# Four-head attention: projections for all heads at once, stacked keys by twelve transfers, masked queries

## The chip, the cores and the metric

The kernel runs on the 8 cores of one Trainium2 chip. Each core takes one image of the batch and works alone; no core waits for another. The metric is the device time of one execution, in microseconds (us), of the slowest core; lower is better.

## What is computed

Four layers follow each other on an image of 128 channels by 24 x 24 points (N = 576). The second, with four heads of 32 channels, is the one that the change touches:

```python
h = group_norm(x.reshape(B, C, N), norm_w, norm_b)          # 8 groups
q = einsum('oc,bcn->bon', q_w, h) + q_b                     # k and v alike
attn = softmax(einsum('bhcn,bhcm->bhnm', q, k) / sqrt(32))  # per head, N x N
out  = einsum('bhnm,bhcm->bhcn', attn, v)
x    = x + einsum('oc,bcn->bon', p_w, out) + p_b
```

The first layer is a small channel attention. The third is an attention with one head of 16 channels on the result. The fourth holds three 3 x 3 convolutions, an attention over points and one over channels. Everything is float32.

## The kernel before

Channels or points lie on the 128 partitions. PSUM is used as four pairs of banks, A to D; each product fills a pair and each reader drains it, and a plan written ahead says who uses which pair in which order. Points are cut into five chunks (`CHUNKS`, the last of 64) and into two halves of 288 (`HALVES`).

Products of float32 are slow on TensorE, and the one-pass type float32r rounds. So scores are made of split values: q and k are each written as a rounded high part and a low part, stacked on partitions (`q_stack`, `k_stack`: high, high, low against high, low, high; 96 rows), and one float32r product over the stack gives the score. A 97th row carries minus the row's maximum in `q_stack`, against a row of ones in `k_stack`, so that the exponential needs no bias. The maxima are made first, from products q x k with the queries on the partitions; they need only the rounded high parts.

The order of the four-head stage is the table `FOUR_HEADS`; every engine walks the same list and does its part of each step:

- `q h`, `k h`: PE projects one head, 96 columns of weights (the head's three times), 2 x 288 points. ScalarE (`head`, L585) evicts q with its bias into `q_stack`; for k it evicts twice, into `k_stack` and unrounded into `k_full`. `low h` (L797) is VectorE's low part of q; GpSimd makes the low part of k (L499).
- `max g h c`: PE makes the scores of 128 queries of half g, head h, chunk c (`top`); VectorE takes the negated row maximum (L804).
- `row g h`: PE turns the maxima into a row by an identity product; ScalarE copies it into row 96 of `q_stack` (L601).
- `st g j t`: PE makes the scores with the keys on the partitions, for heads 2t and 2t+1; ScalarE takes the exponential (L606).
- `sum g t i`: two chunks of exponentials are added, on GpSimd for t = 0 and on VectorE for t = 1 (L450). `den g` (L1159) sums them over keys, `pv g j` (L1141) multiplies with the values, `proj g` projects (L993); VectorE adds `x1` (L829). `vT` makes the transposed values. `qk p` (L1174, L1176) makes q and k of the third layer.

After the table comes the third layer's list (`_late_order`), whose first steps are value products `vT1 2 0`, then two maxima, then `vT1 2 1`, then the first row product and the first exponentials.

At the start, SP's queue issues x, waits for it, then one transfer with the later weights (columns from `CUT` on), and four with the convolution weights `conv_w`; ScalarE's queue issues the first layer's weights. ScalarE rounds the first two convolution weights (L570, L567) ahead of its first part of the four-head stage, and GpSimd makes `conv_l` (L490).

## Time and profile before

| | |
|---|---|
| median of 3 runs | 121.38 us (119.36 to 121.56) |
| the profiled execution | 119.27 us |
| its span, slowest core | 117.4 us |
| PE busy | 111.1 us, 95% of the span |
| VectorE, ScalarE, GpSimd busy | 77.3, 54.1, 55.2 us |
| granted TensorE clock | 1.000 on every core |

The span runs from a core's first to its last instruction; the execution's time has a little around it. Busy time is a sum over stages with different limits. A matmul that waits in the array's pipeline counts as busy. PE is the matmul engine (PEld its weight loads), DVE is VectorE, ACT ScalarE, POOL GpSimd, SP the engine that only issues transfers.

### The profile page before, as it was taken

Reading aid. Unit: us, or ns where it says so; the run is one execution under the profiler, and the core shown is the slowest. Engines: PE = TensorE matmul, PEld = TensorE weight load, DVE = VectorE, ACT = ScalarE, POOL = GpSimd, SP = SyncE. Lnnn points to the kernel's source line nnn. Section 1 sums busy time; section 2 is a strip of 40 time slices with the busy share of each in tenths; the row PEclk is TensorE's granted clock in tenths of the full one; section 3 lists DMA queues with packets and bytes.
Section 4 is the critical chain, followed back from the end, with each engine's and each line's share of the span. In section 5 each row is a group of like instructions: output and inputs, shape, how many; then the busy total and the mean of one; then the engine's idle time right before and its main releaser. Section 6 shows DMA issues by size and latency. Waiting matters only on the chain.

```text
span 117.4 us, 2095 instructions; the slowest of 8 cores (116.0 to 117.4 us)
## 1 busy us (share of the span) xinstructions
PE 111.1 (95%) x759; PEld 81.0 (69%) x759; DVE 77.3 (66%) x168; ACT 54.1 (46%) x114; POOL 55.2 (47%) x57
## 2 busy tenths in 40 slices
PE   6999999999999899999889999999999999999990
PEld 2475546565678546435566988999879998789980
DVE  6454576877978732455786636798984553698961
ACT  4213248697489795702227454034535336132410
POOL 8900073447204405800699500499999980142400
PEclk9999999999999999999999999999999999999999
DMA  2469991000000000000000000000000000000002
GB/s 48 159 196 299 224 369 55 6 3 0 0 0 0 3 0 6 0 0 6 0 0 0 0 0 6 0 0 0 3 6 0 0 0 0 0 0 8 0 0 100
DMA packets 1450, 4.39 MB, mean 37 GB/s; under 512 B 160, under 2 KB 672, under 8 KB 1440
## 3 DMA queue, kind: packets, MB, share of 16 engines
q1 hardware_dynamic: 1152, 3.95, 10.9%
q10 hardware_dynamic: 288, 0.31, 0.9%
q8 instruction: 6, 0.10, 0.3%
q14 instruction: 4, 0.03, 0.1%
HBM read 3.96 MB, written 0.29 MB: 36 GB/s over the span
## 4 chain that ended last, share of the span: by engine, by line
PE 89%; ACT 5%; DVE 2%; issue 1%; DVEq 0%
PE ps_A L993 14%; PE ps_B L993 12%; PE ps_D L1297 10%; PE ps_C L993 9%; PE ps_C L1236 9%; PE ps_C L1213 7%; PE ps_D L993 6%; PE ps_D L1236 4%; PE ps_C L1141 3%; PE ps_D L1141 2%; ACT probs L606 2%; PE ps_D L1159 1%; PE ps_C L1159 1%; PE ps_A L1304 1%; PE ps_B L1319 1%; ACT q_stack L601 1%
## 5 line engine op out<-in xcount | busy, mean ns | idle before, releaser
L1297 PE MATMUL ps_D<-vT,probs 128*128 128x129 f32 (+1 forms) x100 | 13.2, 278 | 0.0
L1297 PEld LDWEIGHTS ps_D<-vT,probs 128*128 128x128 f32 (+1 forms) x100 | 11.7, 180 | 0.5 <-issue 0.2
L450 POOL TENSOR_TENSOR pair_sums<-probs 128x576 f32<-128x576 f32 x4 | 5.7, 1419 | 12.7 <-ACT probs L606 12.6
L656 ACT ACTIVATE q_stack<-probs 128x312 fp32r<-128x312 f32 x8 | 3.7, 461 | 13.2 <-DVE probs L420 13.1
L993 PE MATMUL ps_B<-q_stack,k_stack 97*128 97x128 f32 (+5 forms) x52 | 8.4, 282 | 0.2 <-DVE nrm L804 0.2
L499 POOL TENSOR_TENSOR k_stack<-k_full,k_stack 32x576 fp32r<-32x576 f32 x4 | 5.6, 1391 | 5.7 <-ACT k_full L585 5.7
L993 PEld LDWEIGHTS ps_B<-q_stack,k_stack 97*128 97x128 f32 (+1 forms) x52 | 6.4, 180 | 2.5 <-ACT q_stack L619 1.0
L847 DVE TENSOR_REDUCE nrm<-ps_A 128x1 fp32r<-128x576 f32 (+1 forms) x7 | 5.3, 756 | 4.2 <-PE ps_A L993 4.2
L894 DVE TENSOR_TENSOR k_stack<-probs,q_stack 128x312 fp32r<-128x312 f32 x10 | 7.7, 783 | 0.4 <-ACT q_stack L656 0.3
L853 DVE RECIPROCAL rec<-ps_D 128x1 f32<-128x1 f32 (+1 forms) x10 | 1.7, 167 | 7.8 <-PE ps_D L1297 7.8
L625 ACT ACTIVATE probs<-ps_B 128x512 f32<-128x512 f32 (+1 forms) x8 | 4.3, 540 | 5.3 <-PE ps_B L993 5.3
L993 PE MATMUL ps_A<-k_stack,q_stack 96*128 96x288 f32 (+2 forms) x28 | 6.7, 320 | 0.0
L450 DVE TENSOR_TENSOR pair_sums<-probs 128x576 f32<-128x576 f32 x4 | 2.9, 757 | 5.4 <-ACT probs L606 5.4
L993 PE MATMUL ps_A<-ones 128*128 128x512 bf16 x15 | 5.5, 530 | 1.1 <-DVE minus_half L728 1.1
L804 DVE TENSOR_REDUCE nrm<-ps_A 128x1 fp32r<-128x576 f32 (+1 forms) x7 | 5.3, 752 | 1.7 <-PE ps_A L993 1.7
L523 POOL TENSOR_TENSOR wino_l<-conv_f,wino_h 128x384 fp32r<-128x384 f32 x6 | 6.0, 1007 | 0.4
L804 DVE TENSOR_REDUCE nrm<-ps_B 128x1 fp32r<-128x576 f32 (+1 forms) x7 | 5.3, 755 | 1.2 <-PE ps_B L993 1.2
L420 POOL TENSOR_TENSOR probs<-x_f 128x312 f32<-128x312 f32 x2 | 1.8, 908 | 8.7 <-DVE x_f L870 8.7
L993 PEld LDWEIGHTS ps_A<-k_stack,q_stack 96*128 96x128 f32 (+2 forms) x28 | 3.8, 172 | 1.7 <-issue 1.6
L481 POOL TENSOR_TENSOR rstd<-var_eps,minus_half 128x1 f32<-128x1 f32 x1 | 0.6, 567 | 9.4 <-DVE var_eps L774 9.4
L1236 PE MATMUL ps_C<-q_stack,wino_l 128*128 128x288 f32 x24 | 4.7, 298 | 0.0
L420 POOL TENSOR_TENSOR probs<-sam_f 128x312 f32<-128x312 f32 x2 | 2.0, 997 | 5.9 <-DVE sam_f L873 5.9
(296 smaller groups left out, 297.8 us busy)
## 6 DMA issues: line engine op xcount, KB each, us to landing
conv_f<-conv_w SPq DMA_DIRECT2D x4, 576.0 KB, 11.2
wts<-weights SPq DMA_DIRECT2D x1, 973.0 KB, 6.9
probs<-x SPq DMA_DIRECT2D x1, 288.0 KB, 3.9
wts<-weights ACTq DMA_DIRECT2D x1, 208.5 KB, 4.1
out<-probs SPq DMA_DIRECT2D x1, 156.0 KB, 1.8
out<-probs SPq DMA_DIRECT2D x1, 132.0 KB, 1.9
wts<-weights ACTq DMA_DIRECT2D x1, 96.5 KB, 4.2
```

What stands on the lines that cost most here:

```text
L450: engine.tensor_tensor(pair_sums[:, g, i, 2 * t:2 * t + 2, :], first, second, ALU.add)\
L499: g.tensor_tensor(lo, k_full[HD:2 * HD, step[1], :], lo.bitcast(F32), ALU.subtract)\
L523: g.tensor_tensor(wino_l[:, n, i], whole, wino_h[:, n, i].bitcast(F32), ALU.subtract)\
L625: s.activation(probs1[:, 0:NC - 1, at:at + wide], t.flat[:, 0:(NC - 1) * 128].rearrange("p (c n) -> p c n", c=NC - 1)[:, :, 0:wide], ACT.E ...
L804: v.tensor_reduce(nrm[0:rows, h, c:c + 1], t.ap[0:rows, :, 0:NH], AX.XY, ALU.max, negate=True)\
L847: v.tensor_reduce(nrm1[0:rows, c:c + 1], t.ap[0:rows, :, 0:NH], AX.XY, ALU.max, negate=True)\
L894: v.tensor_tensor(wino_in_l[n][i], wino_in[n][:, i], wino_in_h[n][i].bitcast(F32), ALU.subtract)\
L993: return mm(ap, lhsT, rhs, start=True, stop=True)
L1141: ins = mm(t.ap[h * HD:(h + 1) * HD, 0, 0:NH], vT[0:rows, j, h * HD:(h + 1) * HD], probs[0:rows, j, h, g * NH:(g + 1) * NH], start=product ...
L1213: ins = mm(part_of(t, part), (conv_l if kind == 1 else conv_h)[:, tap, :], pads["x3", "l" if kind == 2 else "h"][:, r0 + ky:r1 + ky, kx:kx ...
L1236: ins = mm(t.ap[:, use.index(i, 2) - 2, 0:NH], (wino_l if kind[0] == "l" else wino_h)[:, n, i, ky, :], (wino_in_l if kind[1] == "l" else w ...
L1297: ins = mm(pv_tile(n, c), probs1[:, j, at:at + wide], vT1[:, j, :], start=j == 0, stop=j == NC - 1)
```

## The change

Projections are made once for all heads: two pairs of products with 128 columns of weights instead of eight with 96. Their results have head h on partitions 32h to 32h + 31. The pieces of the stacks therefore have to change partitions:

- `k_stack` is filled by 12 transfers from SBUF to SBUF on SP's queue (three pieces of 32 x 576 for each head), from `k_hi` and `k_lo`, which VectorE makes (`keys`).
- `q_stack` is filled by copies: the high parts of heads 0 and 1 by ScalarE, those of heads 2 and 3 and all low parts by GpSimd.
- The maxima no longer use the stack. For each head a masked query `q_own` (zeros but for the head's 32 rows) is multiplied with `k_hi` over all 128 rows. `q_own` lies where `wino_l` lies later, `k_full` is gone.
- Two rows (96 and 97) carry the maxima of two heads, with ones or zeros against them, so a `row` step serves two heads.
- The later weights come in four transfers; of the tripled q and k weights only each head's first third is read, in pieces of 32 columns. ScalarE and PE wait for all four.
- `vT` is five steps spread over the order. Its last chunk and the last chunk of the exponentials are padded with zeros, so that `pv` and `den` run over 128 rows.
- `x1` is added by an identity product in PE's `project`, and ScalarE instead of VectorE evicts x2. Both qk steps of the third layer now stand ahead of both `proj`, and in `_late_order` the two maxima ahead of `vT1 2 0`.
- Of the eight pair sums three go to GpSimd (`sum`) and five to VectorE (`add`). Small constants move behind the last maximum. A warming product stands before each of the first six maxima.

The core of the diff:

```diff
+q A, k B, max 0 0 2 D, max 0 0 1 C, max 0 0 0 B, max 0 1 2 D, max 0 1 1 C, max 0 1 0 B, vT 1 D, vT 0 D,
...
+        def stack_piece(queue, h, i):
+            rows, src = [(0, k_hi), (2, k_hi), (1, k_lo)][i]
+            queue.dma_start(k_stack[rows * HD:(rows + 1) * HD, h, :].bitcast(F32), src[h * HD:(h + 1) * HD, :].bitcast(F32))\
+                .then_inc(stacked[h][i], 16)
...
-            sp.dma_start(wts[:, CUT:], weights[:, CUT:]).then_inc(rest_loaded, 16)
+            sp.dma_start(wts[:, CUT:NATURAL[0]], weights[:, CUT:NATURAL[0]]).then_inc(rest_loaded, 16)
+            for at in NATURAL:
+                first = weights[:, at:at + HEADS * SH].rearrange("p (h r) -> p h r", h=HEADS)[:, :, 0:HD]
+                sp.dma_start(wts[:, at:at + C].rearrange("p (h r) -> p h r", h=HEADS), first).then_inc(rest_loaded, 16)
+            sp.dma_start(wts[:, COLS["vT"][0]:], weights[:, COLS["vT"][0]:]).then_inc(rest_loaded, 16)
             for n in range(4):
                 sp.dma_start(conv_f[:, n], conv_w[n]).then_inc(conv_loaded[n], 16)
+            sp.wait_ge(k_hi_ready, 2)
+            for h in (0, 1):
+                for i in (0, 1):
+                    stack_piece(sp, h, i)
+            wait_drained(sp, ("k",))
+            for h in (0, 1):
+                stack_piece(sp, h, 2)
+            for i in (0, 1, 2):
+                for h in (2, 3):
+                    stack_piece(sp, h, i)
...
+                    pool.wait_ge(q_hi_ready, 1)
+                    pool.wait_ge(q_full_ready, 1)
+                    for h in range(HEADS):
+                        own = slice(h * HD, (h + 1) * HD)
+                        g.tensor_tensor(q_stack[2 * HD:SH, h, :], q_full[own], q_hi[own].bitcast(F32), ALU.subtract)\
+                            .then_inc(q_lo_ready, 1)
+                    for h in (2, 3):
+                        for r in range(2):
+                            g.tensor_copy(q_stack[r * HD:(r + 1) * HD, h, :], q_hi[h * HD:(h + 1) * HD].bitcast(F32))\
+                                .then_inc(q_copied[h], 1)
...
+            for two in range(2):
+                s.activation(k_stack[SH:SL, two:HEADS:2, :], w("ident")[SH:SL, SH + two:SH + two + 1].unsqueeze(2)
+                             .broadcast_to([2, 2, N]), ACT.Copy).then_inc(ones_rows_ready, 1)
...
+            def queries():
+                act.wait_ge(bias_ready, HEADS)
+                act.wait_ge(q_own_clear, 1)
+                t = wait_full(act, ("q",))
...
+                own(0, q_own_ready)
+                for dst, done in ((q_hi, q_hi_ready), (q_full, q_full_ready)):
+                    s.activation(apart(dst), t.ap[:, :, 0:NH], ACT.Identity, bias=qk_bias[:, 0:1]).then_inc(done, 1)
+                own(1, q_own_ready)
+                act.wait_ge(q_hi_ready, 1)
+                copies(0)
+                own(2, q_own_ready)
+                own(3, t.drained)
+                copies(1)
...
+            for h in range(HEADS):
+                v.tensor_copy(qk_bias[h * HD:(h + 1) * HD, :], wts[0:HD, at + h:at + 2 * HEADS:HEADS])\
+                    .then_inc(bias_ready, 1)
...
             def project(g):
                 t = take(pe, ("proj", g))
+                wait_drained(pe, ("x1",))
+                mm(t.flat[:, 0:NH], w("ident"), x1[:, g, :], start=True, stop=False)
                 wait_drained(pe, ("acc", g))
-                one(t.flat[:, 0:NH], w("pT"), att[:, g * NH:(g + 1) * NH]).then_inc(t.full, 1)
+                mm(t.flat[:, 0:NH], w("pT"), att[:, g * NH:(g + 1) * NH], start=False, stop=True).then_inc(t.full, 1)
```

How the order moves. First TensorE where the stage begins, before the change (`hn,wts` is a projection, `k_stack,q_stack` a maximum's product):

```order
L993 MATMUL ps_A<-hn,wts 96x288 x2
L993 MATMUL ps_B<-hn,wts 96x288 x2
L993 MATMUL ps_C<-hn,wts 96x288 x2
L993 MATMUL ps_D<-k_stack,q_stack 128x288 x2
L993 MATMUL ps_A<-hn,wts 96x288 x2
L993 MATMUL ps_B<-k_stack,q_stack 128x288 x2
L993 MATMUL ps_D<-hn,wts 96x288 x2
L993 MATMUL ps_C<-k_stack,q_stack 128x288 x2
```

The same place after it (`qk_parts,wino_l` is a maximum's product of masked query and `k_hi`, `ones` a warming product):

```order
L1068 MATMUL ps_A<-hn,wts 128x288 x2
L1068 MATMUL ps_B<-hn,wts 128x288 x2
L1068 MATMUL ps_D<-ones 128x512
L1068 MATMUL ps_D<-qk_parts,wino_l 128x288 x2
L1068 MATMUL ps_C<-ones 128x512
L1068 MATMUL ps_C<-qk_parts,wino_l 128x288 x2
L1068 MATMUL ps_B<-ones 128x512
L1068 MATMUL ps_B<-qk_parts,wino_l 128x288 x2
```

Projections no longer stand between the maxima; both end before the first one.

ScalarE at the same place, before (evictions of q and k, then rows and values):

```order
L585 ACTIVATE q_stack<-ps_A,wts 96x576
L585 ACTIVATE k_stack<-ps_B,wts 96x576
L585 ACTIVATE k_full<-ps_B,wts 32x576
L585 ACTIVATE q_stack<-ps_C,wts 96x576
L585 ACTIVATE q_stack<-ps_A,wts 96x576
L585 ACTIVATE k_stack<-ps_D,wts 96x576
```

And after (`wino_l` is `q_own`, the first `qk_parts` is `q_hi`, `pair_sums` is `q_full`):

```order
L642 ACTIVATE qk_parts<-ps_A,qk_bias 128x576
L642 ACTIVATE pair_sums<-ps_A,qk_bias 128x576
L632 ACTIVATE wino_l<-ps_A,qk_bias 32x576
L637 ACTIVATE q_stack<-qk_parts 32x576 x2
L632 ACTIVATE wino_l<-ps_A,qk_bias 32x576 x2
L637 ACTIVATE q_stack<-qk_parts 32x576 x2
L663 ACTIVATE q_stack<-ps_B 2x2x384
L652 ACTIVATE vT<-ps_D 128x512
L655 ACTIVATE vT<-ps_D 64x128
L669 ACTIVATE probs<-ps_B 128x2x288
```

All of ScalarE's work on q now stands in one block ahead of the first row and the first exponential; the first `own`, not shown, stands just ahead of it.

## Rows read from the trace of the kernel before

**Rows 1.** The page's first line: the spans of the cores.

```profile
span 117.4 us, 2095 instructions; the slowest of 8 cores (116.0 to 117.4 us)
```

**Rows 2.** The page's chain of work that ended last, by engine.

```profile
PE 89%; ACT 5%; DVE 2%; issue 1%; DVEq 0%
```

**Rows 3.** Busy time by stretch: PE, PEld, DVE, ACT, POOL (instructions), clock, DMA share, GB/s.

```profile
33.20:50.20 17.00, 16.37 (x142) 9.98 (x140) 9.83 (x14) 13.95 (x26) 6.83 (x5) 1.00 0.00 1
```

**Rows 4.** Timeline, TensorE's products: start us, us, engine, line, out<-in, shapes, count.

```profile
39.46 0.53 PE L993 MATMUL ps_D<-q_stack,k_stack 97*128 97x288 f32 x2 [0.43 <-ACT q_stack L601]
39.83 0.45 PE L993 MATMUL ps_C<-q_stack,k_stack 97*128 97x288 f32 x2
40.12 0.43 PE L993 MATMUL ps_B<-k_stack,q_stack 96*128 96x288 f32 x2
```

**Rows 5.** Timeline: the events at which the stage is cut.

```profile
20.80 0.76 DVE L804 TENSOR_REDUCE nrm<-ps_D 128x1 fp32r<-128x576 f32 x1 [0.71 <-PE ps_D L993]
...
33.21 0.65 ACT L606 ACTIVATE probs<-ps_D 64x576 f32<-64x576 f32 x1
...
60.65 0.22 PE L993 MATMUL ps_B<-ident_r,nrm 128*1 128x128 f32 x1
```

**Rows 6.** The chain of work in order of time: start us, us, what (with weight loads).

```profile
18.37 0.97 PE ps_B L993 x4
...
30.80 1.52 PE ps_C L993 x10
...
49.22 1.73 PE ps_C L1159 x24
...
53.16 0.68 PE ps_C L1174 x2
53.84 0.48 PE ps_C L1176 x2
...
54.81 1.11 PE ps_D L1141 x16
```

**Rows 7.** Timeline, VectorE and GpSimd behind the group norm.

```profile
16.06 2.63 POOL L490 TENSOR_TENSOR conv_l<-conv_f,conv_h 128x1152 fp32r<-128x1152 f32 x1
...
16.96 0.57 DVE L785 TENSOR_SCALAR hn<-ps_D,gscale,goff 128x288 f32<-128x288 f32 x1
17.45 1.27 DVE L788 TENSOR_SCALAR bn_var_eps<-wts 128x2 f32<-128x2 f32 x1
18.63 0.15 DVE L789 TENSOR_TENSOR qk_lo_b<-wts 128x1 f32<-128x1 f32 x1
```

**Rows 8.** Timeline, the first layer: GpSimd's clear, and ScalarE before vexp.

```profile
3.97 2.01 POOL L477 MEMSET k_stack<- 1x2304 f32 x1
...
9.21 0.31 ACT L558 ACTIVATE vexp<-ps_B,ngmax 32x64 f32<-32x64 f32 x1 [3.03 <-DVE ngmax L752]
```

**Rows 9.** Groups by shape in the four-head stage: busy us, mean ns, idle before.

```profile
L585 ACT ACTIVATE q_stack<-ps_A,wts 96x576 fp32r<-96x576 f32 x2 | 1.5, 737 | 0.4 <-PE ps_A L993 0.3
...
L499 POOL TENSOR_TENSOR k_stack<-k_full,k_stack 32x576 fp32r<-32x576 f32 x4 | 5.6, 1391 | 5.7 <-ACT k_full L585 5.7
```

**Rows 10.** DMA: queues (packets, MB, share of 16 engines); issues (KB, us to landing); issuing times.

```profile
q1 hardware_dynamic: 1152, 3.95, 10.9%
q10 hardware_dynamic: 288, 0.31, 0.9%
...
out<-probs SPq DMA_DIRECT2D x1, 156.0 KB, 1.8
...
5.08 3.19 SPq L461 DMA_DIRECT2D conv_f<-conv_w  x4
```

**Rows 11.** Timeline, ScalarE's wait for the second transfer of conv_w.

```profile
16.45 0.94 ACT L567 ACTIVATE wino_h<-conv_f 128x384 fp32r<-128x384 f32 x2 [1.44 <-DMA conv_f<-conv_w]
```

**Rows 12.** Timeline, two maxima on VectorE, the second ready in line.

```profile
29.32 0.76 DVE L804 TENSOR_REDUCE nrm<-ps_A 128x1 fp32r<-128x576 f32 x1 [0.44 <-PE ps_A L993]
30.00 0.75 DVE L804 TENSOR_REDUCE nrm<-ps_B 64x1 fp32r<-64x576 f32 x1
```

More of the change, by code:

```diff
@@ L58 @@
 WINO_IMAGES = ("x3", "sam", "cam")
-SH, SL = 3 * HD, 3 * HD + 1
+SH, SL = 3 * HD, 3 * HD + 2
+PIECES = 3
 SH1, SZ1, SL1 = 4 * MID, 96, 97
@@ L332, in program @@
         whole = lambda t: t[:].rearrange("p h n -> p (h n)")
+        q_hi, k_hi, k_lo = (qk_parts[:, i] for i in range(3))
+        q_own = wino_l[:].rearrange("p n i y o -> p (n i y o)")[:, 0:HEADS * N].rearrange("p (h n) -> p h n", h=HEADS)
         sums = pair_sums[:].rearrange("p g i h n -> p (g i h n)")
@@ L338, in program @@
                                 for part in range(2))
+        q_full = sums[:, 3 * HEADS * NH + 2 * NH:]
         m2, even, odd = (sums[:, i * NH:(i + 1) * NH] for i in range(3))
         wino_f = [t.rearrange("p (i y o) -> p i y o", i=3, y=KSIZE) for t in
-                  (sums[:, 3 * NH:3 * NH + TAPS * C],
-                   *(whole(k_full)[:, i * TAPS * C:(i + 1) * TAPS * C] for i in range(2)))]
+                  (sums[:, 3 * NH + i * TAPS * C:3 * NH + (i + 1) * TAPS * C] for i in range(3))]
         warm_lhsT = ones[:].bitcast(BF16)[:, 0:128]
@@ L1105, in row @@
                     c_at, rows = CHUNKS[c]
-                    wait_drained(pe, ("max", g, h, c))
-                    ins = one(t.ap[0:1, h % 2, c_at - at:c_at - at + rows], nrm[0:rows, h, c:c + 1],
+                    for h in (2 * two, 2 * two + 1):
+                        wait_drained(pe, ("max", g, h, c))
+                    ins = one(t.ap[0:2, 0, c_at - at:c_at - at + rows], nrm[0:rows, 2 * two:2 * two + 2, c],
                               ident_r[0:rows, 0:rows])
@@ L1182, in _ @@
             for step in four_head_order:
-                if step[0] not in ("low", "sum"):
-                    {"q": lambda h: head("q", h), "k": lambda h: head("k", h), "max": top, "vT": values, "row": row,
+                if step[0] not in ("q", "sum", "add"):
+                    {"k": queries_keys, "max": top, "vT": values, "row": row,
                      "st": scores, "pv": weighted, "den": denominators, "proj": project, "qk": qk}[step[0]](*step[1:])
```

214 lines of the change are left out of this document (115 added, 99 removed).

## The prediction, written before the result

> **What bounds the kernel now.** Start with the spans: the eight cores lie within 1.4 us, so it is not one core's accident, and the slowest, 117.4 us, is read from here on [rows 1]. The profiled execution took 119.27 us, 1.9 us more than that span; it is 1.7% under the median of 121.38 and beside the lowest run, 119.36. All sums below are made against 119.27.
>
> The chain that ended last is 89% TensorE [rows 2], which sounds like an engine at its limit. The stages say otherwise. In the middle of the four-head stage PE counts as busy for 16.37 of 17.0 us [rows 3], yet a matmul record includes its fill: when the next is ready, pairs of 288 columns start under 0.3 us apart, while a pair that had to wait takes 0.53 us until its reader can start [rows 4]. So PE there is partly waiting in disguise. I therefore cut the stage at the events that hand over: the first row maximum on VectorE at 20.80, the first exponential on ScalarE at 33.2, the last one's end at 50.2 (the bounds of the stretch in [rows 3]), and the first row product of the next block at 60.65 [rows 5]. What comes behind it, 56.7 us, keeps its instructions and sizes, but that its first value products now stand behind its first two maxima (part D).
>
> **Part A, up to the first maximum.** PE now projects eight times (q and k of each head), each pair of 288-column f32 products 0.97 us behind the one before [rows 6]. The change projects twice; 6 x 0.97 = 5.8 us of PE work go. The two that stay end where the first two did, at about 19.35. What can start later is VectorE: it first makes four small bias copies, SBUF to SBUF, right after hn. Today's first operation in that place takes 1.27 us for two elements a partition: it begins at 17.45 and ends at 18.72, just as GpSimd's conv_l, begun at 16.06, ends at 18.69 [rows 7]. I take it that the copies wait for it too: 18.72 plus three of 0.15, so 19.15. Then two key evictions of 0.57 (the hn row), to 20.3, a warming product, which I put at a pair's 0.25, and a fresh pair of 0.53: first maximum at **21.1**, 0.3 later than now. The Trainium skill (SBUF — State Buffer, Who interferes with whom) says that VectorE's copies and scalar operations between SBUF operands and any GpSimd instruction exclude each other for a whole instruction, the first to start winning; by the rule the first maximum comes at 21.1, with the copies free of it at 20.9. The trace's 1.27 us agrees.
>
> Ahead of that I cost three edits at nothing. Two ScalarE writes of one-rows (1152 columns each) lie in its 3.03 us of idle time before vexp: by twice the 0.74 us of 576 columns they take 3.0 us at most [rows 8, 9]. The two clears on GpSimd (2.01 us each by the clear of 2304 columns) end near 8.2, long before conv_l. If either cover failed, the price would be the rest beyond it [rows 8].
>
> The weights are the third: one transfer of 973 KB becomes four, without 256 KB, but with 1024 pieces of 128 bytes. Two rows bound a piece: 288 packets of 0.31 MB took 0.9% of 16 engines' 117.4 us, 59 ns each; 1152 of 3.95 MB took 10.9%, 178 ns each for 3.4 KB, so 7 ns by bytes [rows 10]. With 64 pieces per engine that is 0.4 to 3.8 us, against 0.4 us for the same bytes in the old form and 0.8 us saved by the 16 KB that each engine no longer moves: -0.8 to +2.5 us on what is queued behind, the conv_w transfers. ScalarE waits for the second of them until 16.45 and then evicts x1 (0.94 + 0.74, to 18.2) [rows 9, 11]; since the bias copies hold its first query until 19.15, it has 0.9 us of slack. I take +0.5 (nearer the bytes, since most packets seen are larger) and so nothing; the upper end costs 1.6 us. The Trainium skill (DMA: Bandwidth & Descriptors, Specifications) puts line rate at pieces of 512 bytes or more and a read-modify-write below; that pushes toward the upper end, and no row here decides.
>
> **Part B, to the first exponential (now 12.4 us).** Today VectorE alternates maxima with the low parts of q, and waits for PE, which is projecting. In the new order ten maxima stand before the first st, with only cheap products between (a masked query is 128 rows deep; I cost a pair by its columns, as 96 and 97 rows show). Maxima ready in line start 0.68 us apart [rows 12]: 21.1 + 6.8 = **27.9**. ScalarE has its own path. From 19.15: own 0, q_hi, q_full, own 1 at 0.74 [rows 9], two copies, own 2 and own 3, two copies: six of 0.74, and four that read SBUF and not PSUM at 0.65 (the first exponential's time), 7.0 together, to 26.2. A row of 2 x 384 columns lies between 0.74 and 0.74 x 768/576 = 0.99; with 0.85 it is 27.0, and the values' 640 columns, 0.85 too, give 27.9 as well. Both meet, so B ends at 27.9, 5.3 us earlier than now.
>
> The stacks: keys by 12 transfers on SP's queue, issued behind the four conv_w. Four issues took 3.19 us, 0.80 each, with data in flight, and the shortest landing is 1.8 us [rows 10]. By these, from 20.3, six (heads 0 and 1) have landed at 26.9 at the latest, twelve at 31.7; an issue of no cost would have all there by 22.9 (the low part of k, 0.8 later than its high part). The first st needs six at 27.0; the first st of heads 2 and 3 comes after 15 maxima, 31.3. Nothing behind them on SP but the output. GpSimd: q_full at 21.4, four low parts of 1.39 to 27.0 (heads 0 and 1 by 24.2), then four copies for heads 2 and 3, each 0.50 (a quarter of a clear of 2304 columns) to 1.39 (two inputs): 29.0 to 32.6. I take 0.95, the middle: 30.8. The transfers' upper end is 0.4 us late, the copies' 1.3 us [rows 8, 9]; I take neither.
>
> **Part C, the exponentials (now 17.0 us).** In this stretch ScalarE now runs 26 operations (20 exponentials, 6 rows) in 13.95 us, 0.54 each, and idles 3.05 [rows 3]. Twenty and three larger rows are 10.8 + 1.8 = 12.6. The other ten maxima interleave (6.8 us, and VectorE has little else), PE has 30 pairs of 0.29, five pv of 0.55 and rows: some 12. Two engines at over 80% and four banks handed round: I take 2.0 us of idle, 14.6, to **42.5**. Lower end 12.6, upper 17.0 (nothing gained). The pair sums, five on VectorE and three on GpSimd (four each now), fall behind the maxima and under the exponentials.
>
> **Part D, to the next block (now 60.65 - 50.2 = 10.45 us).** PE starts den 1.0 us before the last exponential ends, as now, at 41.5. Its list: two den of 1.73, five pv of 1.11 / 2 = 0.55 (now three stand there), eight f32 products between 0.48 and 0.68, say 0.55 (six now; the two more are the identity products that replace VectorE's additions of x1) [rows 6]: 10.6, to 52.1. The two maxima 0.8, then all five value products, 1.5, of which two are done beforehand now: first row product at **54.4**. VectorE's second normalise follows den 1 while PE still has three products that don't need it, and the evictions of x2, now ScalarE's, are covered by the two maxima.
>
> Sum: A and B -5.3, C -2.4, D +1.45 (11.9 against 10.45): 60.65 becomes 54.4, -6.25. 119.27 - 6.25 = **113.0 us**.
>
> **Rivals.** (1) Likeliest: as summed, 111 to 115: 0.58. (2) C keeps its 17.0, since stalls of one bank pass to the next engine in order (0.43 us before the pair at 39.46 in [rows 4] is such a one): +2.4, 115.4, with late copies on GpSimd 116.7: 0.20. For it: PE's order is fixed. Against: ScalarE has less before it. (3) No idle in C: -2.0, 111.0, down to 110.6: 0.06. (4) Small pieces at their upper end: +1.6, 114.6: 0.05. (5) TensorE's clock. It is granted at 1.00 throughout now, 2.4 GHz [rows 3]. Between 20.3 and 27.9 the new order leaves PE about ten pairs, six fillers and the values, 2.9 + 1.4 + 1.5 = 5.8 of 7.6 us. Should it fall to 1.2 GHz there, 11.6 us are needed: +4.0 at least, and more if it stays into C, 117 to 120: 0.06. (6) Slower than before: the 12 transfers land one after another. At 1.9 us each (the output's landing) the last is there at 43.1 instead of 31.3: +11.8, 124.8. It decides from (31.3 + 6.25 - 20.3) / 12 = 1.44 us each. Against: four conv_w issues were let in 0.8 us apart while data flowed: 0.05. That the change does less than it says is case 2.
>
> **Numbers.** Faster or slower means 2% beyond 121.38's level, about what a measurement here can tell from no change. Cases 1 to 4 are faster, 5 about the same, 6 slower: 0.89, 0.06, 0.05. The range holds 1 to 4 and reaches into 5: **110.6 to 117.4**; case 1's own is 111 to 115.
>
> **What would show it.** Bias copies that end with conv_l; first maximum at 21.1; first exponential at 27.9; last exponential's end at 42.5; first row product of the next block at 54.4; and 56.7 us behind it. A wait of PE for a DMA at the first st, a granted clock under 1.00, or idle time on ScalarE over 3 us between the exponentials would refute B, B or C.

## The result, and the profile after

| | before | after |
|---|---|---|
| median, runs in turn on one chip (4 each) | 120.37 us (119.29 to 121.56) | 113.72 us (113.48 to 114.10) |
| ratio, with its interval | | 0.953 (0.949 to 0.958) |
| the profiled execution | 119.27 us | 113.85 us |
| its span, slowest core | 117.4 us | 112.1 us |
| PE, VectorE, ScalarE, GpSimd busy | 111.1, 77.3, 54.1, 55.2 us | 103.9, 77.3, 54.8, 59.0 us |

The forecast was 113.0 us, between 110.6 and 117.4; the kernel became faster by 4.7%. Some executions are 2 us or more longer, mostly because one or two cores fall behind the others (in the two of them that were traced, from the first layer on); the ratios leave them out, so a median can lie higher than its ratio tells.

The page now names core 1 as the slowest; the rows of before were those of core 5. So I read both. First the cores, then the busy time by stretch on core 5, where the exponentials now run (it answers to [rows 3]), and on core 1 around its first maxima:

```profile
core 1: 112.1 us, clock 0.985
...
core 5: 111.5 us, clock 0.998
```

```profile
28.00:43.50 15.50, 14.78 (x122) 9.55 (x124) 11.27 (x19) 13.48 (x23) 6.92 (x7) 1.00 0.03 7
```

```profile
19.00:21.00 2.00, 0.41 (x3) 0.39 (x3) 1.85 (x6) 1.41 (x3) 0.00 (x0) 1.00 0.07 27
21.00:22.00 1.00, 1.00 (x7) 0.80 (x7) 1.00 (x3) 0.97 (x2) 0.30 (x1) 0.91 0.30 74
22.00:25.00 3.00, 3.00 (x11) 2.18 (x11) 2.69 (x5) 2.90 (x5) 2.85 (x3) 0.50 0.44 104
25.00:26.00 1.00, 1.00 (x9) 1.00 (x8) 0.83 (x2) 0.95 (x3) 1.00 (x1) 0.88 0.48 115
```

The timeline of core 5 at the events that cut the stage (the rows answer to [rows 5, 7]):

```profile
15.87 1.06 DVE L855 TENSOR_SCALAR hn<-ps_D,gscale,goff 128x288 f32<-128x288 f32 x2
15.88 2.62 POOL L522 TENSOR_TENSOR conv_l<-conv_f,conv_h 128x1152 fp32r<-128x1152 f32 x1 [0.50 <-ACT conv_h L613]
...
16.84 2.25 DVE L861 COPY qk_bias<-wts 32x2 f32<-32x2 f32 x4
...
20.84 0.75 DVE L886 TENSOR_REDUCE nrm<-ps_D 128x1 fp32r<-128x576 f32 x1
...
28.13 0.65 ACT L669 ACTIVATE probs<-ps_B 128x576 f32<-128x576 f32 x1 [0.16 <-PE ps_B L1068]
...
43.21 0.64 ACT L669 ACTIVATE probs<-ps_A 64x576 f32<-64x576 f32 x1
...
54.65 0.22 PE L1068 MATMUL ps_B<-ident_r,nrm 128*1 128x128 f32 x1
```

The first exponential came 5.1 us earlier (33.21 to 28.13), the exponentials take 15.7 us instead of 17.0 (28.13 to 43.21 + 0.64), and the way from their end to the next block's first row product takes 10.8 instead of 10.45. That is -5.1 - 1.3 + 0.35 = -6.0 at the last of these events. Behind it lie 56.8 us as before.

Of these 6.0 us, 0.6 are not the change's. Core 5 was the slowest core before because it came to hn late, at 16.47, and in this execution it came there at 15.87; in the mean of the eight cores hn starts at 15.6 us before and at 15.8 after. From hn to the first exponential it was 16.75 us on every core before, and is 12.26 on core 5 now. So from hn on core 5 gained 5.4 us. The row of before, core 5:

```profile
16.47 1.06 DVE L785 TENSOR_SCALAR hn<-ps_D,gscale,goff 128x288 f32<-128x288 f32 x2
```

The cores on which the bias copies took 1.83 us (11.86 from hn) gained 5.8, and core 1 gained 4.6, for it needs 13.04 us there. The same places on core 1:

```profile
16.34 2.62 POOL L522 TENSOR_TENSOR conv_l<-conv_f,conv_h 128x1152 fp32r<-128x1152 f32 x1 [1.11 <-ACT conv_h L613]
...
16.69 2.86 DVE L861 COPY qk_bias<-wts 32x2 f32<-32x2 f32 x4
...
21.30 0.75 DVE L886 TENSOR_REDUCE nrm<-ps_D 128x1 fp32r<-128x576 f32 x1
```

And TensorE's wait in that stretch, from the list of waits of core 1:

```profile
PE ps_D L1068 <- DVE qk_parts L875: 2.0, 1, 2.0
```

Read them together: conv_l starts late, the four copies finish only behind it, TensorE stands idle for 2.0 us, and from 21 us on its granted clock leaves 1.00 for 0.50, the 1.2 GHz level; it is back at 1.00 at 26 us. This core's first exponential comes at 28.75, 0.6 behind core 5's: 0.46 of it stand already at the first maximum, and only 0.16 come behind it (7.45 us from there to the first exponential, for 7.29), so the low clock itself cost little here.

### The profile page after: what moved, and what is told of

Read it like the earlier page. It is cut to its first block, busy times and chain, and to the rows that moved or that the text cites. A ratio compares the mean times of both kernels' runs of the same rounds, so it can differ in the third digit from the quotient of the medians.

```text
span 112.1 us, 2070 instructions; the slowest of 8 cores (110.8 to 112.1 us)
## 1 busy us (share of the span) xinstructions
PE 103.9 (93%) x735; PEld 79.4 (71%) x735; DVE 77.3 (69%) x171; ACT 54.8 (49%) x112; POOL 59.0 (53%) x61
## 4 chain that ended last, share of the span: by engine, by line
PE 82%; DVE 5%; ACT 4%; DMA 4%; issue 2%; POOL 1%; DVEq 0%; POOLq 0%
PE ps_D L1382 11%; PE ps_B L1068 10%; PE ps_C L1321 9%; PE ps_A L1068 9%; PE ps_C L1298 7%; PE ps_D L1068 7%; PE ps_C L1068 6%; PE ps_D L1321 4%; DMA wts<-weights 4%; PE ps_C L1224 3%; PE ps_B L1224 2%; DVE qk_bias L861 2%; PE ps_C L1242 1%; PE ps_A L1389 1%; PE ps_B L1404 1%
## 5 line engine op out<-in xcount | busy, mean ns | idle before, releaser
L1382 PE MATMUL ps_D<-vT,probs 128*128 128x129 f32 (+1 forms) x100 | 13.2, 278 | 0.0
L723 ACT ACTIVATE q_stack<-probs 128x312 fp32r<-128x312 f32 x8 | 3.7, 461 | 13.2 <-DVE probs L433 13.1
L459 POOL TENSOR_TENSOR pair_sums<-probs 128x576 f32<-128x576 f32 x3 | 4.7, 1583 | 8.6 <-ACT probs L669 8.6
L924 DVE TENSOR_REDUCE nrm<-ps_A 128x1 fp32r<-128x576 f32 (+1 forms) x7 | 5.3, 755 | 4.2 <-PE ps_A L1068 4.2
L532 POOL TENSOR_TENSOR q_stack<-pair_sums,qk_parts 32x576 fp32r<-32x576 f32 x4 | 5.6, 1402 | 3.0 <-ACT pair_sums L642 2.7
L1068 PEld LDWEIGHTS ps_B<-q_stack,k_stack 97*128 97x128 f32 (+3 forms) x50 | 6.0, 177 | 1.2 <-ACT q_stack L686 1.0
L563 POOL TENSOR_TENSOR wino_l<-pair_sums,wino_h 128x384 fp32r<-128x384 f32 x6 | 6.7, 1134 | 0.0
L557 POOL TENSOR_TENSOR wino_h<-pair_sums,conv_f 128x384 fp32r<-128x384 f32 x6 | 6.5, 1078 | 0.2
L558 POOL TENSOR_TENSOR pair_sums<-pair_sums,conv_f 128x384 f32<-128x384 f32 x6 | 6.3, 1047 | 0.0
L459 DVE TENSOR_TENSOR pair_sums<-probs 128x576 f32<-128x576 f32 x5 | 3.7, 777 | 3.6 <-ACT probs L669 3.6
L669 ACT ACTIVATE probs<-ps_D 128x576 f32<-128x576 f32 x7 | 4.5, 650 | 0.9 <-PE ps_D L1068 0.8
L1321 PE MATMUL ps_C<-q_stack,wino_h 128*128 128x288 f32 x24 | 4.7, 304 | 0.0
```

Of the source, the lines that this page charges most:

```text
L459: engine.tensor_tensor(pair_sums[:, g, i, 2 * t:2 * t + 2, :], first, second, ALU.add)\
L532: g.tensor_tensor(q_stack[2 * HD:SH, h, :], q_full[own], q_hi[own].bitcast(F32), ALU.subtract)\
L557: g.tensor_tensor(wino_h[:, n, i], both, g1, op).then_inc(wino_mid_hi[n], 1)
L558: g.tensor_tensor(wino_f[n][:, i], both, g1, op).then_inc(wino_f_ready[n], 1)
L563: g.tensor_tensor(wino_l[:, n, i], whole, wino_h[:, n, i].bitcast(F32), ALU.subtract)\
L924: v.tensor_reduce(nrm1[0:rows, c:c + 1], t.ap[0:rows, :, 0:NH], AX.XY, ALU.max, negate=True)\
```

## The experiments

The variants are the changed kernel with one edit each. They were timed beside the kernel before on three chips, each with its own before (119.1 to 119.4 us). Since the cores start the stage up to 1 us apart, I also measured three distances in the traces that do not depend on this start: from hn's first instruction to the first exponential, from there to the start of the last exponential, and from there to the next block's first row product. Within one kernel they agree to about 0.1 us between cores: the first one on cores where the bias copies took 1.83 us or were moved (on one core of the run with the copies moved it is 11.68), the last one on cores where TensorE's granted clock stayed at 1.00. In the kernel before they agree within 0.03 us on all eight cores.

| kernel | hn to first exp | first to last exp | last exp to row | ratio to before |
|---|---|---|---|---|
| kernel before | 16.75 | 16.32 | 11.11 | 1 |
| changed kernel | 11.86 | 15.08 | 11.44 | 0.954 |
| bias copies early | 11.15 | 15.08 | 11.44 | 0.948 |
| weights packed | 11.87 | 15.08 | 11.44 | 0.955 |
| six dummy projections | 14.95 | 15.09 | 11.44 | 0.981 |
| own rows first | 11.44 | 15.15 | 11.44 | 0.953 |
| values first | 11.86 | 15.08 | 11.24 | 0.954 |
| x1 on VectorE | 11.86 | 15.09 | 11.97 | 0.971 |
| x1 on VectorE, fillers | 11.86 | 15.08 | 11.95 | 0.962 |
| values together | 12.23 | 15.07 | 11.45 | 0.957 |
| half maxima | 11.50 | 14.83 | 11.44 | |
| small exponentials | 11.86 | 15.43 | 11.25 | |
| four edits together | 10.87 | 15.07 | 11.25 | 0.946 |

The changed kernel itself, again, beside the first three variants:

> The changed kernel itself, once more, as the level for the experiments beside it on the same chip. Expected 113.5 us, 0.95 of the kernel before. What it is to show besides: whether the transfers of conv_w land late on every core again and whether a granted clock under 1.00 appears between 20 and 26 us.

113.56 us, ratio 0.9541 (0.9525 to 0.9556). In its trace conv_h, the first reader of conv_w, starts at 12.5 to 14.9 us, so conv_w lands late on most cores again. The bias copies took 2.29 us at most, and no core's granted clock fell between 22 and 26 us: the fall on core 1 above is not in every execution.

**Do six projections less bring part B?** My sum put 5.8 us of TensorE's work there. The run puts six pairs of such products back, in place of the warming products ahead of the first six maxima, with nothing of their evictions:

```diff
-                    warm(t.ap[:, 0], FILL["max"])
+                    for half in range(2):
+                        one(t.ap[:, half, 0:NH], w("qT")[:, 0:C], hn[:, half, :])
```

> In place of the warming product before each of the first six maxima stands a pair of f32 products of the removed projection's size, whose result the maximum's product overwrites. Theory A (the first stage was paced by PE's projections): each of the six adds 0.97 - 0.25 us to PE, which then needs about 1.25 us per maximum against VectorE's 0.68, so the first exponential comes 3 us later, about 31, and the time rises by 2.5 to 3.5 us. Rival B (ScalarE's evictions paced it, and pace it now): the first exponential moves by less than 1 us and the time by less than 1 us.

117.07 us, ratio 0.981 (0.976 to 0.985). The first exponential comes 3.1 us later and everything behind it keeps its distances. The timeline of TensorE (core 5) has a maximum only every 1.24 us (19.72, 20.96, 22.20):

```profile
19.72 0.64 PE L1068 MATMUL ps_D<-qk_parts,wino_l 128*128 128x288 f32 x2
20.20 1.13 PE L1068 MATMUL ps_C<-hn,wts 128*128 128x288 f32 x4
20.96 0.64 PE L1068 MATMUL ps_C<-qk_parts,wino_l 128*128 128x288 f32 x2
21.44 1.14 PE L1068 MATMUL ps_B<-hn,wts 128*128 128x288 f32 x4
22.20 0.64 PE L1068 MATMUL ps_B<-qk_parts,wino_l 128*128 128x288 f32 x2
```

So the fewer projections carry 3.1 of the 4.9 us by which the distance from hn fell (16.75 to 11.86). The other 1.8 belong to what this run leaves as the change has it, among it the evictions of eight projections; that was not taken apart.

**The bias copies.** Four copies of two elements stand behind hn on VectorE. The run moves them ahead of the last statistics, when GpSimd is idle:

```diff
+            dve.wait_ge(rest_loaded, 4 * 16)
+            at = COLS["q_b"][0]
+            for h in range(HEADS):
+                v.tensor_copy(qk_bias[h * HD:(h + 1) * HD, :], wts[0:HD, at + h:at + 2 * HEADS:HEADS])\
+                    .then_inc(bias_ready, 1)
...
-            at = COLS["q_b"][0]
-            for h in range(HEADS):
-                v.tensor_copy(qk_bias[h * HD:(h + 1) * HD, :], wts[0:HD, at + h:at + 2 * HEADS:HEADS])\
-                    .then_inc(bias_ready, 1)
```

> Only the four bias copies on VectorE are moved: from behind hn to the idle time before the group's mean comes back. Theory A (the copies wait for GpSimd's conv_l, and with it for conv_w's landing): the 1.8 to 2.9 us that they now take fall to 0.7, the first maximum comes 0.7 us earlier on a core where conv_w was early and up to 1.3 us where it was late, PE no longer sits idle for 2 us before it, and the time falls by 0.5 to 1.3 us, to 112.2 to 113.0. Rival B (the copies wait for nothing, the first maximum is set by ScalarE and the key evictions): under 0.2 us.

112.71 us, ratio 0.9476 (0.9455 to 0.9497): 0.85 us less than the changed kernel beside it. The copies' row in the timeline of core 5, where nothing of GpSimd runs beside them:

```profile
14.16 0.72 DVE L846 COPY qk_bias<-wts 32x2 f32<-32x2 f32 x4
```

0.72 us instead of 1.83 to 2.86, in all eight cores. This is the wait that part A foretold. From hn on it was worth 0.71 us on cores whose copies took 1.83 (11.15 for 11.86), and up to 1 us more where conv_l is late. Ahead of hn 0.13 us of it are lost again (7.68 us from ngmax to hn for 7.55), since the copies now hold up the statistics. Only 0.3 of the 0.7 us are won at the first maximum, where VectorE now waits 1.46 us for the key projection; 0.4 to 0.5 come behind it, since ScalarE's block on q starts earlier too. On one core ScalarE's rounding of conv_w, which landed late, now ends only after hn and holds up that block, and the distance is 11.68. The Trainium skill (SBUF — State Buffer, Who interferes with whom) says that a VectorE copy in its two-port mode and a GpSimd instruction exclude each other for a whole instruction. The rows agree: on core 5 of the changed kernel the first of the four copies is recorded from 16.84 to 18.52, conv_l ends at 18.50 and the last copy at 19.09.

**The small pieces of the weights.** The run stores the q and k weights packed, so that one transfer of whole rows takes the place of four:

```diff
-            sp.dma_start(wts[:, CUT:NATURAL[0]], weights[:, CUT:NATURAL[0]]).then_inc(rest_loaded, 16)
-            for at in NATURAL:
...
-            sp.dma_start(wts[:, COLS["vT"][0]:], weights[:, COLS["vT"][0]:]).then_inc(rest_loaded, 16)
+            sp.dma_start(wts[:, CUT:], weights[:, CUT:]).then_inc(rest_loaded, 16)
```

> The host lays the q and k weights out without the tripling, so that the later weights come in one transfer of the same bytes and in no piece under 5 KB. Theory A (1024 pieces of 128 bytes hold conv_w back): ScalarE's rounding of the first conv_w starts 1.5 to 3 us earlier on most cores than in the changed kernel, conv_l too, and the time falls by 0.3 to 1.0 us through the bias copies. Rival B (pieces cost no more than their bytes): rounding starts within 0.3 us of the changed kernel's, the time within 0.2 us.

Ratio 0.9554 (0.9523 to 0.9585), against 0.9541: no difference. Yet conv_h starts at 12.2 us in the mean of the cores (11.2 to 13.2), and at 14.1 in the changed kernel (12.4 to 15.0); in the kernel before it was 12.4 (10.3 to 14.3). SP's queue shows where most of this comes from, first on core 5 of the changed kernel, then on core 5 of this run:

```profile
4.70 0.33 SPq L474 DMA_DIRECT2D wts<-weights  x1
5.07 1.02 SPq L477 DMA_DIRECT2D wts<-weights  x2
6.13 0.50 SPq L478 DMA_DIRECT2D wts<-weights  x1
6.68 3.29 SPq L480 DMA_DIRECT2D conv_f<-conv_w  x4
```

```profile
4.49 0.33 SPq L474 DMA_DIRECT2D wts<-weights  x1
4.87 2.27 SPq L476 DMA_DIRECT2D conv_f<-conv_w  x4
```

Three transfers more are issued ahead of conv_w, at some 0.5 us each, so the first conv_w is issued at 6.4 us instead of 4.9 in the mean (4.7 in the kernel before). From this issue to conv_h it takes 7.7 us in the changed kernel, 7.3 in this run and 7.7 in the kernel before, with single cores between 5.9 and 9.1. So 1.5 of the 1.9 us are the issuing of three more transfers, and 0.4 at most are left for the size of the pieces; the run changes both together, and no run here has the small pieces alone. The Trainium skill (DMA: Bandwidth & Descriptors, Specifications) expects pieces under 512 bytes to be slow; these 0.4 us do not tell.

The delay mostly costs nothing, because conv_l waits for GpSimd's rstd too. Where conv_h is last of all, as on core 1 above, it acts through the copies: those took 1.82 to 1.84 us on every core of this run, but 2.25, 2.68 and 2.86 on three cores of the changed kernel.

**ScalarE's order.** In the changed kernel TensorE waits for ScalarE to give bank A back, core 5:

```profile
24.94 0.50 PE L1068 MATMUL ps_A<-qk_parts,wino_l 128*128 128x288 f32 x2 [0.59 <-ACT wino_l L632]
```

The run evicts heads 2 and 3 ahead of the copies:

```diff
                 own(1, q_own_ready)
-                act.wait_ge(q_hi_ready, 1)
-                copies(0)
                 own(2, q_own_ready)
                 own(3, t.drained)
+                act.wait_ge(q_hi_ready, 1)
+                copies(0)
                 copies(1)
```

> Against the changed kernel, ScalarE evicts its own rows of heads 2 and 3 ahead of the four copies (two of q's rows, two of k's) that only the two-part products want. Bank A then comes free two copies earlier. In the changed kernel maximum 7 starts 1.31 us after maximum 6 (24.17, 25.48), where maxima in line start 0.68 apart, so 0.6 us are in it. Theory A (this wait is on the path of the first stage): the maxima behind the seventh move up by 0.3 to 0.6 us, the first exponential by as much, and the time is 0.3 to 0.6 us under the changed kernel's level (113.56 beside before's 119.18), so near 113.1, ratio to before 0.949. Theory B (ScalarE's own list or the rows' products set the first exponential): maximum 7 is earlier, but the first exponential stays within 0.2 us of 27.5 to 28.2, and the ratio stays at 0.954.

That product comes at 23.95 on core 5 here, and the first exponential 0.42 us earlier by its distance, so in the trace A holds. The ratio, 0.9525 (0.9497 to 0.9553), cannot tell it from nothing. I had summed ScalarE's block but not set it against bank A. With this wait gone, the first st waits 0.2 us for GpSimd's piece of `q_stack`, so GpSimd comes next on this path.

**The spread of the values.**

```diff
-max 0 1 0 B, vT 1 D, vT 0 D,
-max 0 2 0 A, vT 3 D, max 0 3 2 C, row 0 0 B, vT 2 D, max 0 3 0 A, vT 4 D, max 0 2 2 C, st 0 0 0 B,
+max 0 1 0 B, vT 1 D, vT 0 D, vT 3 D, vT 2 D, vT 4 D,
+max 0 2 0 A, max 0 3 2 C, row 0 0 B, max 0 3 0 A, max 0 2 2 C, st 0 0 0 B,
```

> Undoes one part of the change alone: the five value products of the stage stand together again behind the first six maxima, and are not spread among the maxima and rows. Theory A: their 1.2 to 1.5 us of TensorE work hold up maxima 7 to 10, and the first exponential comes 0.5 to 0.9 us later, ratio to before 0.958 to 0.961. Theory B: they fall into the wait of TensorE before maximum 7 (1.31 us between maxima 6 and 7 where 0.68 is usual), and cost nothing: ratio 0.954.

Ratio 0.9572 (0.9541 to 0.9604); the first exponential 0.37 us later. That is between both theories: the first value products fill the wait for bank A, and 0.37 us are left. The edit also brings three warming products more, as these stand ahead of each early maximum that does not follow a value product, so 0.37 is an upper bound for the spread itself.

**The next block's first maxima.** TensorE waits there for ScalarE's eviction of x2 (waits of the changed kernel, core 5):

```profile
PE ps_B L1068 <- ACT x L674: 0.5, 1, 0.5
```

```diff
-    order = [m[0], m[1], ("vT1", 2, 0), ("vT1", 2, 1), r[0], s[0], m[2], r[1], s[1], m[3], r[2], p[0], s[2], m[4], r[3],
+    order = [("vT1", 2, 0), m[0], m[1], ("vT1", 2, 1), r[0], s[0], m[2], r[1], s[1], m[3], r[2], p[0], s[2], m[4], r[3],
```

> Against the changed kernel, one value product of the next block stands ahead of that block's first two maxima, as it did before the change. In the changed kernel TensorE waits 0.5 us for ScalarE's eviction of x2 before the first of these maxima. Theory A: the product (about 0.25 to 0.31 us) fits into this wait, and the first row product comes 0.25 to 0.5 us earlier, ratio to before 0.950 to 0.952 against 0.954. Theory B: value products need the same x2 eviction, or their own normalise, as late as the maxima do; then nothing is gained, ratio 0.954.

Ratio 0.9542 (0.9516 to 0.9568). The row product came 0.20 us earlier in all cores, less than the least that A asked for, and the time did not show it: VectorE's last q_stack then holds TensorE for 0.28 us ahead of the value product.

**The identity product.** I had put it at +1.1 us of TensorE's list. The run takes it away and lets VectorE add x1 again:

```diff
-                mm(t.flat[:, 0:NH], w("ident"), x1[:, g, :], start=True, stop=False)
-                mm(t.flat[:, 0:NH], w("pT"), att[:, g * NH:(g + 1) * NH], start=False, stop=True).then_inc(t.full, 1)
+                one(t.flat[:, 0:NH], w("pT"), att[:, g * NH:(g + 1) * NH]).then_inc(t.full, 1)
...
+                v.tensor_tensor(x2[:, g * NH:(g + 1) * NH], t.flat[:, 0:NH], x1[:, g, :], ALU.add)\
+                    .then_inc(t.drained, 1)
```

> Undoes one part of the change alone: VectorE adds x1 while it evicts the projection, as before, and the two identity products and ScalarE's eviction of x2 are gone. Theory A (my sum: between the last exponential and the next block TensorE's list sets the time): two f32 products of 0.48 us go, and the first row product of the next block comes 0.7 to 1.0 us earlier, ratio to before 0.946 to 0.948. Theory B: the end of the stage is set by VectorE's chain behind the last pv (normalise, addition, each between two products), and taking the identity products away gives 0 to 0.3 us back or even costs up to 0.3: ratio 0.952 to 0.957.

117.8 us, ratio 0.971 (0.967 to 0.975): 2 us slower than the changed kernel, which neither theory had. That is the least it costs, for its six executions took 115.57 to 118.17 us and the ratio is that of the two shortest. Two things happen. First, TensorE's 0.97 us are gone and a wait of 2.0 us takes their place, since VectorE's two additions queue behind its four stack pieces (from the waits of core 7):

```profile
PE ps_B L1069 <- DVE x L905: 2.0, 1, 2.0
```

That costs 0.53 us net (11.97 for 11.44 on the three cores whose clock stays at 1.00). Second, on the other five cores the granted clock falls behind this wait. Busy time by stretch, core 7, and core 4, where it does not fall:

```profile
50.00:54.00 4.00, 2.00 (x10) 1.37 (x9) 2.79 (x6) 0.74 (x2) 3.84 (x5) 1.00 0.02 6
54.00:56.00 2.00, 2.00 (x14) 1.45 (x13) 1.93 (x4) 0.00 (x0) 1.87 (x3) 0.67 0.00 0
56.00:60.00 4.00, 4.00 (x17) 2.90 (x17) 2.16 (x3) 2.22 (x6) 3.34 (x4) 0.50 0.00 0
60.00:64.00 4.00, 4.00 (x22) 3.88 (x22) 1.28 (x3) 1.02 (x3) 0.00 (x0) 0.50 0.00 0
```

```profile
50.00:54.00 4.00, 2.00 (x15) 1.69 (x14) 3.04 (x7) 0.21 (x1) 3.92 (x5) 1.00 0.02 6
...
56.00:60.00 4.00, 3.74 (x33) 3.30 (x32) 2.51 (x6) 2.18 (x8) 2.10 (x3) 1.00 0.00 0
```

Core 4 runs 33 matmuls between 56 and 60 us, core 7 only 17. Their spans are 110.9 and 116.2 us, 1.2 of it by core 4's earlier start. To see whether the idle time is the cause, the next run keeps all of this and puts six warming products into the wait, in the free half of bank D:

```diff
                 one(t.flat[:, 0:NH], w("pT"), att[:, g * NH:(g + 1) * NH]).then_inc(t.full, 1)
+                if g == 1:
+                    warm(uses["proj", 0].ap[:, 1], 6)
```

> As the run with x1 added on VectorE, with six warming products (512 columns, bf16) behind the second projection, in the 2.00 us in which TensorE waited there for VectorE. Theory A (the granted clock fell in that run because TensorE stood idle): the clock stays at 1.00 behind the stage on all cores, the first row product of the next block still comes 11.97 us behind the last exponential's start, 0.5 us later than in the changed kernel, and the time is 114.0 to 114.3 us where before takes 119.2 to 119.5: ratio 0.956 to 0.960 instead of 0.971. Theory B (it fell by chance, or because of the fp32 products ahead of the wait): clock and ratio as in that run, 0.967 to 0.975.

The last distance is 11.94 to 11.96 us on all eight cores, the clock stays at 1.00 from 50 to 62 us on all of them, and the ratio is 0.962 (0.960 to 0.964) instead of 0.971. In the six executions of the run before, four to seven cores each had a mean granted clock under 0.99; in the five of this one it is none to two. Core 0's stretches and its remaining wait:

```profile
50.00:54.00 4.00, 3.32 (x16) 1.95 (x16) 2.79 (x6) 0.98 (x2) 3.84 (x5) 1.00 0.03 6
54.00:56.00 2.00, 2.00 (x17) 1.49 (x15) 1.70 (x4) 0.13 (x1) 1.87 (x3) 1.00 0.00 0
```

```profile
PE ps_B L1069 <- DVE x L905: 0.7, 1, 0.7
```

That decides for the idle time. The ratio ends a little above A's range. In the profiled execution the slowest core's clock fell in the earlier place, between 22 and 26 us, behind its own bias copies of 2.91 us; how much of the excess over the range that makes was not measured apart. So the two identity products, with ScalarE's eviction that goes with them, are worth 0.5 us directly, and another 1.1 us or more (0.971 against 0.962) because TensorE is not idle there. The kernel before also adds x1 on VectorE and kept its clock; there one addition stands ahead of all four stack pieces and the other ahead of two, four value products stand in the wait, and TensorE waits 0.9 us. An order with the additions first was not run.

**What paces the exponentials?** Every variant above leaves 15.07 to 15.15 us between the first and the last exponential. Two runs change one engine each:

```diff
-                v.tensor_reduce(nrm[0:rows, h, c:c + 1], t.ap[0:rows, :, 0:NH], AX.XY, ALU.max, negate=True)\
+                v.tensor_reduce(nrm[0:rows, h, c:c + 1], t.ap[0:rows, :, 0:NH // 2], AX.XY, ALU.max, negate=True)\
```

> Each row maximum of the four heads on VectorE is taken over half of the keys (the other half is left out of the maximum), so that one costs some 0.45 us instead of 0.75. Asks what paces the exponentials: from the first one's start to the last one's it is 15.08 us in the changed kernel, and in every variant so far. Theory A (ScalarE's list paces: 20 exponentials and three rows, 13.8 us busy of 15.7): the 15.08 us fall by no more than 0.5, though the first exponential comes 1 to 2 us earlier, since ahead of it the maxima stand in line 0.67 us apart. Theory B (VectorE's maxima and pair sums pace it, 11.35 us busy of 15.7): they fall by 1 to 2 us.

```diff
                              scale=HD ** -0.5).then_inc(t.drained, 1)
+                at = 1 + (g * NC + j) * 2 + two
+                s.activation(act_spare[:, at:at + 1], minus_half[:, 0:1], ACT.Exp)
```

> One exponential of a single column is added on ScalarE behind each of the 20 (0.20 us by the same operation at 2.94 us of the changed kernel's trace; some of it may overlap its neighbours), 2 to 4 us more for ScalarE, and nothing else changes. Theory A (ScalarE paces the exponentials): the 15.08 us grow by nearly all that is added, less at most 0.5. Theory B (ScalarE's 1.9 us of idle time take it, since TensorE and VectorE pace it): they grow by 0 to 1.5 us.

Busy time from the first exponential to the last one's end or a little behind it, core 5 (the changed kernel, the half maxima, the small exponentials; PE, PEld, DVE, ACT, POOL):

```profile
28.13:43.85 15.72, 15.00 (x129) 9.61 (x131) 11.35 (x19) 13.83 (x23) 7.14 (x7) 1.00 0.03 6
```

```profile
27.23:42.69 15.46, 14.79 (x129) 9.60 (x131) 9.58 (x19) 13.84 (x24) 6.96 (x8) 1.00 0.06 15
```

```profile
28.12:44.20 16.08, 15.21 (x131) 9.71 (x133) 12.46 (x19) 15.27 (x43) 6.66 (x7) 1.00 0.03 8
```

Taking 1.8 us from VectorE shortened the stage by 0.25 (and brought the first exponential 0.36 us earlier, not 1 to 2); giving ScalarE 1.4 us more lengthened it by 0.35, of which 0.2 came back behind it. Each is one execution, but its eight cores agree within 0.05 us. By its expectation the first run ruled VectorE out as the pacer, and the second did the same for ScalarE. Neither sets the 15.08 us alone. TensorE is what is left, with 15.0 of 15.7 us busy and most of the chain, but no run here shortened its list, so this is an inference; that the handing round of the four banks between three engines sets the pace, and none of them by itself, is not ruled out.

**All four edits.** Copies early, weights packed, own rows first, values first:

> Four small edits of the changed kernel together: the bias copies stand ahead of the statistics on VectorE; the weights come in one transfer with qT and kT packed; ScalarE's own rows of heads 2 and 3 stand ahead of its four copies; one value product of the next block stands ahead of its first two maxima. From the single runs: copies early -0.85 us; own rows -0.4 us (from the end of the bias copies to the first exponential 8.63 us, where it is 9.04 in the changed kernel); value product -0.27 us (from the last exponential to the next row product 11.24 instead of 11.51 or 11.45); packed weights 0 to -0.5, since conv_l starts up to 1.5 us earlier but hn waits for rstd. Theory A (these are terms of one path and add up): 113.56 - 1.5 = 112.0 us on a chip whose before is 119.2, at the lowest 111.5, ratio 0.935 to 0.941. Theory B (with the copies early another path, ScalarE's own list, sets the first exponential, so that only one of the first two edits counts): 112.4 to 112.8, ratio 0.943 to 0.947.

Ratio 0.9455 (0.9417 to 0.9492), in B's range and above A's. The first distance is 10.87 us, 0.99 under the changed kernel's. The early copies gave 0.71 of it and the own rows alone would give 0.42, so they nearly add up in the trace; the lowest of its times was 112.23 us. But its interval overlaps that of the early copies alone, so that moving four small copies is the one improvement that the times show.

## Why the prediction was right in its total, and where its steps were off

- **Part A: the mechanism held, its time in part by luck.** The copies wait for conv_l, as forecast, and on core 5 they end at 19.09 (19.15) and the first maximum comes at 20.84 (21.1). But these forecasts count from an hn at 16.47, and hn came at 15.87. From hn to the first maximum the forecast is 4.63 us; it was 4.56 where the copies took 1.83, 4.97 on core 5 and 5.59 on core 1. The step that failed is the slack: I let a late conv_w act through ScalarE alone ("it has 0.9 us of slack"), while it holds up conv_l and, through it, the copies.
- **"Ahead of that I cost three edits at nothing": the one-rows cost something on some cores.** From VectorE's ngmax to hn it took 7.55 us on every core before. It took 7.78 on core 5 and 7.96 on core 2 after, where ScalarE was still writing the rows (2.21 us) when vexp was ready, and up to 8.26 in the repeated run. The slowest core was not among them.
- **Weights: mis-sized, and for another reason.** "I take +0.5 (nearer the bytes, since most packets seen are larger)": conv_h came 1.7 us later in the mean. That this lies within the two ends I gave is luck. The ends priced the pieces, and from the first conv_w's issue to its reader nothing changed in the mean (7.7 us before and after, with fewer bytes and smaller pieces together); the delay is the issuing of three more transfers, for which the sum had no term. The sum survived since another wait, rstd's, stands beside it on most cores.
- **Part B: 0.5 us too short.** From the first maximum to the first exponential it took 7.3 us on most cores for 6.8; that core 5 stands at 28.13 for 27.9 owes 0.6 us to its early hn. "Maxima ready in line start 0.68 us apart" took all ten as ready, and the seventh waited for bank A: with the own rows first the same stretch takes 6.9. GpSimd's copies took 0.70 us each (2.81 for four), where I took 0.95. The stacks were not late: at the first st of either pair of heads the list of waits has only one of 0.3 us, for a row.
- **Part C failed by 1.1 us**, 15.7 instead of 14.6. "Twenty and three larger rows are 10.8 + 1.8 = 12.6": ScalarE was busy for 13.8, because the 0.54 us that I used was a mean over exponentials and short rows, and an exponential alone is 0.65 in a record, and 0.53 (42.68 to 43.21) to 0.55 us from start to start even in line. The 2.0 us of idle time came out as 1.9. But the experiments show that ScalarE's sum was not what sets the stage. "PE has 30 pairs of 0.29": between 28.20 and 42.55 TensorE starts 28 pairs, 3 rows and 5 pv. Without the pv (3.0 us), the rows (0.9) and the waits shown (0.7) this leaves 9.8 of 14.35 us, 0.35 us a pair. With 0.35 my "some 12" becomes near 14. In [rows 4] both sizes stood, 0.37 and 0.29; I took the smaller.
- **Part D was 1.1 us too long**, 10.8 for 11.9, which paid for part C; that is luck, as the two have different causes. The chain of work, core 5, shows the terms that [rows 6] had priced:

```profile
42.62 1.59 PE ps_C L1242 x24
44.21 1.94 PE ps_B L1224 x32
46.15 1.46 PE ps_B L1242 x24
47.61 0.48 PE ps_B L1224 x8
48.09 0.68 PE ps_A L1259 x2
48.78 0.48 PE ps_A L1261 x2
...
52.21 0.42 ACT x L674
...
52.67 0.53 PE ps_B L1068 x2
53.20 0.26 PE ps_A L1068 x2
53.47 1.26 PE ps_C L1068 x10
```

Two den took 3.05 for 3.46, five pv 2.42 for 2.75, eight f32 products 4.1 for 4.4, five value products 1.26 for 1.5, and den began 1.25 us ahead of the last exponential's end instead of 1.0. Against that stands the wait of 0.5 us for x2: "the evictions of x2 ... are covered by the two maxima" was wrong, since the first maximum takes the very bank that x2 leaves.
- **The sum.** -6.25 us was forecast. From hn on core 5 gained 5.4: 0.8 less in A and B (12.26 us for 11.43), 1.1 less in C, 1.1 more in D.
- **Rival 2, no gain in part C,** came by half: C lost 1.3 of the 2.4 us that the sum gave it.
- **Rival 5, the clock,** was given 0.06 and as the cause of 117 to 120 us it did not come. In small it did: core 1, 2.0 us idle, then 1.2 GHz for some 4 us, which cost it 0.16 us. I had looked for it between 20.3 and 27.9 by the share of work, and did not ask what the copies do on a core where conv_w lands late.
- **Rival 6 fell.** Twelve transfers were issued in 7.7 us and landed 2.0 us after their issue in the median, beside each other; only one after another would have cost time.

## What to carry to other kernels

Price a wait at the core where its input lands last, and look at what stands idle behind it: here four copies of two elements took 1.83 us on some cores and 2.86 on the slowest. Splitting a transfer costs the queue its issuing time, here 0.5 us for each more, whatever its pieces. A product that only replaces an addition on another engine can pay twice, by taking that engine off the path and by keeping TensorE from an idle stretch after which, on some cores, it runs slower. And where two engines each are busy for over 85% of a stage, take the size of a pair from the rows at their usual distance, not from the best two in line, and expect an edit on one of them to move the stage by a fraction of its own size (here 0.14 and 0.24 of it).

## What was unexpected of the hardware

- TensorE's clock after idle time. In the profiled execution of the variant with x1 on VectorE it waited 2.0 us on every core; five cores then ran at 1.2 GHz for stretches between about 3 and 10 us, three did not. The same happened at the other wait: in the profiled executions of the changed kernel and of five variants (own rows first, half maxima, small exponentials, x1 on VectorE with and without fillers) one core each had bias copies of 2.86 to 3.00 us, and its granted clock between 22 and 26 us was 0.57 to 0.68 in the mean. On every core whose copies took 2.72 us or less it was 1.00.
- VectorE and GpSimd adding at once: the pair sums on GpSimd took 1.41 us alone and up to 1.91 when one of VectorE's ran beside them, while VectorE's stayed at 0.75 to 0.82. From the list by tile, core 5 of the changed kernel:

```profile
L459 DVE TENSOR_TENSOR pair_sums<-probs x5: 751/759/822, 37.0 to 42.9; 128x576 f32<-128x576 f32 x5
L459 POOL TENSOR_TENSOR pair_sums<-probs x3: 1408/1426/1907, 30.9 to 41.7; 128x576 f32<-128x576 f32 x3
```

- Twelve transfers from SBUF to SBUF, 72 KB each, issued in 7.7 us, from the page's list of issues (the last column is the median us from issue to landing):

```profile
k_stack<-qk_parts SPq DMA_DIRECT2D x12, 72.0 KB, 2.0
```
